# Scores on 32-row strips, weighted means on alternating column groups, and idle bf16 products between the steps

**Profiler page.** The page is one execution under the profiler, slowest core; times in us unless marked ns, Lnnn a source line. Parts: engine busy times, 40 slices in busy tenths (PEclk is TensorE's granted clock), DMA queues, the critical chain, the costliest instruction groups (busy, mean ns, idle before and its releaser), DMA issues.

```text
span 3232.6 us, 57960 instructions
## 1 busy us (share of the span) xinstructions
PE 2798.5 (87%) x19616; PEld 2362.2 (73%) x19616; DVE 1728.9 (53%) x5227; ACT 1010.9 (31%) x1887; POOL 1536.3 (48%) x1759
## 2 busy tenths in 40 slices
PE   4488998999999998999999899989959999999980
PEld 3377777777777777777777777777748888888870
DVE  3456666666666666666666666666622222212218
ACT  0033333333333333333333333333312222222210
POOL 1325555555455555455554555555534444444450
PEclk8779898888888888888888888888879999999995
DMA  6900000000000000000000000000022323333317
GB/s 185 223 9 12 12 14 16 9 9 10 11 13 13 10 9 10 9 13 7 7 8 8 10 10 7 8 8 8 11 59 78 92 79 86 88 88 94 88 49 199
DMA packets 161733, 135.90 MB, mean 42 GB/s; under 512 B 45974, under 2 KB 132692, under 8 KB 161704
## 3 DMA queue, kind: packets, MB, share of 16 engines
q1 hardware_dynamic: 67016, 80.24, 8.8%
q10 hardware_dynamic: 53184, 43.16, 5.3%
q0 software_dynamic: 41504, 12.13, 2.1%
HBM read 85.58 MB, written 71.29 MB: 49 GB/s over the span
## 4 chain that ended last, share of the span: by engine, by line
PE 48%; DVE 17%; issue 15%; POOL 8%; DMA 5%; ACT 4%; SPq 1%; DVEq 1%; POOLq 1%; ACTq 0%
PE ps L616 17%; PE ps L555 12%; POOL choice_y L1020 6%; PE ps L565 5%; DMA choice_y<-rt,eu 4%; PE ps L625 4%; PE ps L595 3%; DVE rt L1221 3%; PE ps L568 2%; DVE qkb L1229 2%; PE ps L542 2%; DVE qm L1274 2%; ACT qkb L828 1%; PE ps L604 1%; ACT qk L831 1%
## 5 line engine op out<-in xcount | busy, mean ns | idle before, releaser
L555 PE MATMUL ps<-qm,keys 128*82 128x164 f32 x4096 | 733.6, 333 | 81.0 <-DVE qm L1274 81.0
L555 PEld LDWEIGHTS ps<-qm,keys 128*82 128x82 f32 x4096 | 630.1, 169 | 115.7 <-issue 102.4
L787 ACT ACTIVATE big<-ps 82x656 f32<-82x656 f32 x512 | 363.2, 709 | 824.5 <-PE ps L555 824.5
L616 PE MATMUL ps<-big,va 82*32 82x164 f32 x4096 | 569.9, 326 | 0.0
L1020 POOL DMA_INDIRECT choice_y<-rt,eu x384 | 365.9, 953 | 404.8 <-DVE rt L1327 303.2
L1133 DVE TENSOR_REDUCE mx<-ps 82x4 f32<-82x656 f32 x512 | 411.7, 835 | 216.7 <-PE ps L595 209.9
L616 PEld LDWEIGHTS ps<-big,va 82*32 82x32 f32 x4096 | 374.6, 116 | 120.1 <-issue 6.5
L974 POOL DMA_INDIRECT slots_x<-x,scu x256 | 367.1, 1434 | 111.2 <-issue 111.2
L874 ACT ACTIVATE big<-ps,b1c 128x656 f32<-128x656 f32 x256 | 206.6, 807 | 557.5 <-PE ps L739 557.5
L750 PE MATMUL ps<-spare,big 128*128 128x128 f32 (+1 forms) x3072 | 365.2, 277 | 1.5 <-DVE rt L1327 1.5
L750 PEld LDWEIGHTS ps<-spare,big 128*128 128x128 f32 (+1 forms) x3072 | 335.1, 176 | 15.8 <-issue 1.7
(11 more groups left out here) (144 smaller groups left out, 3465.9 us busy)
## 6 DMA issues: line engine op xcount, KB each, us to landing
spare<-in_w SPq DMA_DIRECT2D x128, 256.0 KB, 2.6
slots_x<-zeros ACTq DMA_DIRECT2D x4, 5289.0 KB, 51.9
spare<-slots_x SPq DMA_DIRECT2D x64, 322.5 KB
choice_y<-zeros ACTq DMA_DIRECT2D x32, 328.0 KB
store<-in_x SPq DMA_DIRECT2D x64, 108.0 KB
choice_y<-rt,eu POOLq DMA_INDIRECT x384
big<-choice_y ACTq DMA_DIRECT2D x16, 320.0 KB
spare<-choice_y ACTq DMA_DIRECT2D x16, 320.0 KB
```

The lines of the kernel that those rows point to most:

```text
L555: ins = pe.matmul(bank(p, j, HALF, g * N, (g + 1) * N), keys[p][:, j, g, s * HALF:(s + 1) * HALF], qm[p][:, g, :], start=True, stop=True)
L616: ins = pe.matmul(ps[32 * j:32 * j + 32, 4 * p, g * N:(g + 1) * N], va[p][:, s, h, :], pT[p][:, s, 2 * j + g, :], start=(s == 0), stop=(s ...
L787: act.activation(pT[p][:, s, 4 * half:4 * half + 4, :].rearrange("p (b g) n -> p b (g n)", b=2), R[p][0:HALF, 2 * half:2 * half + 2, 0:2 * ...
```

**Starting point.**

| | before |
|---|---|
| time, median of 3 | 3235.61 us (3235.03 to 3241.51) |
| profiled execution | 3234.25 us, span 3232.6 us |
| TensorE (PE) matmuls | 2798.5 us, 87% |
| weight loads (PEld) | 2362.2 us, 73% |
| VectorE (DVE) | 1728.9 us, 53% |
| ScalarE (ACT) | 1010.9 us, 31% |
| GpSimd (POOL) | 1536.3 us, 48% |
| mean granted clock | 0.887 |

**Task.**

```python
# layer 0 (q and k also get a rotary embedding)
attn = softmax(einsum('bhqd,bhkd->bhqk', q, k) * SCALE, axis=-1)
out = einsum('bhqk,bhkd->bhqd', attn, v)
h = h + out.reshape(b, n, c) @ Wproj.T + bproj
# layer 1, on layernorm(x)
scores = einsum('bqhd,bkhd->bhqk', q, k) * dh ** (-0.5)
p = softmax(scores, axis=-1)
x = x + einsum('bhqk,bkhd->bqhd', p, v).reshape(B, S, H) @ wo
```

**Patch.** The f32 scores read the keys from the head's own 32 partitions, with no spread copy; in each call the products alternate between two strips. The weighted means of a call go over two heads, alternating between their two column groups. `keep_clock` issues bf16 products of 512 columns from a tile of zeros into bank 3, whose results nothing reads, at four places. The spread copies of ScalarE, their tile and their semaphores go, and the expert stage gets a tile `eT` of its own.

```diff
 scores:
                 if s == 0:
-                    pe.wait_ge(keys_ready[p], c2(n, a))
                     pe.wait_ge(qm_ready[p], c2(n, a))
...
                 for g in range(2):
                     for j in (2 * half, 2 * half + 1):
-                        ins = pe.matmul(bank(p, j, HALF, g * N, (g + 1) * N), keys[p][:, j, g, s * HALF:(s + 1) * HALF],
-                                        qm[p][:, g, :], start=True, stop=True)
+                        r = 32 * j
+                        ins = pe.matmul(bank(p, j, HALF, g * N, (g + 1) * N),
+                                        qk[p][r:r + 32, 2 + g, s * HALF:(s + 1) * HALF],
+                                        qm[p][r:r + 32, g, :], start=True, stop=True)
...
+            def keep_clock(p, count):
+                for i in range(count):
+                    pe.matmul(bank(p, 3, 128, 0, 512), idle[:, 0:128], idle[:, :], start=True, stop=True)
...
 weighted:
-                heads = ((0, 4, 1, 5), (2, 6), (3, 7))[part]
-                if part < 2:
-                    pe.wait_ge(exp_done[p], c8(n, a, 1, part))
-                for h in heads:
-                    j, g = h % 4, h // 4
+                pe.wait_ge(exp_done[p], c8(n, a, 1, part))
+                for g in range(2):
                     for s in range(2):
-                        ins = pe.matmul(ps[32 * j:32 * j + 32, 4 * p, g * N:(g + 1) * N], va[p][:, s, h, :],
-                                        pT[p][:, s, 2 * j + g, :], start=(s == 0), stop=(s == 1))
-                if part == 2:
+                        for j in (2 * part, 2 * part + 1):
+                            ins = pe.matmul(ps[32 * j:32 * j + 32, 4 * p, g * N:(g + 1) * N], va[p][:, s, 4 * g + j, :],
+                                            pT[p][:, s, 2 * j + g, :], start=(s == 0), stop=(s == 1))
+                if part == 1:
                     ins.then_inc(o_ps[p], 1)
...
 half of TensorE, la == 1:
                         scores(hp, ha, hn, 1, 1)
+                    keep_clock(lp, 3)
                     pe.wait_ge(xh_ready[lp], c2(lnum, 1))
                     turn(lp, 0, xh[lp], xT_ps[lp])
                     if heavy:
                         weighted(hp, ha, hn, 0)
                     project(lp, 1, lnum)
+                    keep_clock(lp, 3)
                     for s in range(2):
                         for i in range(2):
                             max_scores(lp, 1, lnum, s, i)
-                        if heavy:
-                            weighted(hp, ha, hn, 1 + s)
+                        if heavy and s == 0:
+                            weighted(hp, ha, hn, 1)
...
 la == 0:
                     if more:
+                        keep_clock(lp, 2)
                         pe.wait_ge(xh_ready[lp], c2(lnum, 0))
...
                         weighted(hp, ha, hn, 1)
-                        weighted(hp, ha, hn, 2)
 both:
+                if heavy:
+                    keep_clock(hp, 3)
                 if more:
                     max_turn(lp, la, lnum)
...
 ScalarE:
-            def spread_keys(p, a, n):
-                for j in range(4):
-                    ins = act.activation(keys[p][32 * j:32 * j + 32, j, :, :], qk[p][32 * j:32 * j + 32, 2:4, :], ACT.Identity)
-                ins.then_inc(keys_ready[p], 1)
```

More of the change, by code:

```diff
@@ L71, in program @@
         ident = sb("ident", [128, 128])
+        idle = sb("idle", [128, 512], BF16)
         trif = sb("trif", [HALF, HALF])
@@ L121, in program @@
         qkb = two("qkb", [128, 4, N], BF16)
-        keys = two("keys", [128, 4, 2, N])
+        eT = two("eT", [128, CAP])
         qm = two("qm", [128, 2, N])
@@ L185, in program @@
         eu = two("eu", [128, MAIN + 1], U32)
-        eT = [k[:, :, :, :].rearrange("p j g n -> p (j g n)")[:, 0:CAP] for k in keys]
         ey = [r[:, :, :].rearrange("p g n -> p (g n)")[:, 0:(MAIN + 1) * H].rearrange("p (c h) -> p c h", h=H) for r in rt]
@@ L241, in program @@
         qkb_ready = sems("qkb_ready")
-        keys_ready = sems("keys_ready")
         v_ready0 = sems("v_ready0")
@@ L840, in half @@
                 if la == 1:
-                    act.wait_ge(qk_copied[lp], lnum * 2 + 2)
-                    spread_keys(lp, 1, lnum)
                     if lp == 1:
@@ L847, in half @@
                         ).then_inc(choices_zeroed, 16)
-                elif more:
-                    act.wait_ge(qk_roped[lp], c1(lnum))
-                    spread_keys(lp, 0, lnum)
                 if heavy and ha == 0 and not first(hn) and la == 0:
@@ L1032, in _ @@
             dve.memset(allb[:, :], 1.0)
+            dve.memset(idle[:, :], 0.0)
             dve.memset(taken[0][:, :], 0.0).then_inc(taken_ready, 1)
@@ L1035, in _ @@
                 dve.memset(bank(p, 0, 128, 2 * N, 32 * BLOCKS), 1.0)
-                dve.memset(keys[p][:, :, :, :], 0.0)
                 dve.memset(mx[p][:, :, :], 0.0)
```

**Forecast.** TensorE, partly running slow, was taken to bound the attention stage; its work falls from 61 to about 44 us per four half-steps, but chains leave 54 to 55 of 67.6, saving 13 us times 32, 416 us: 2,815 us, range 2,690 to 2,960.

**Effect.** Change in run time: +6.6%.

The kernel became slower: 3452.5 us median (3448.5 to 3461.7, four runs) against 3238.56 us (3235.03 to 3244.71), a ratio of 1.066 with a 95% interval of 1.063 to 1.069. I had forecast 2,815 us.

The account below looks back on a forecast made before the run.

Parts of the forecast that it names:

- That f32 products on strips overlap: Attention stage, f32 scores, strips two at a time: warm scores from 0.17 to about 0.09 us each, some 9 us per four half-steps.
- That the cold stretches, 9 us per round, would be won back: Attention stage: behind each wait TensorE's clock is at its lower level; these stretches cost some 9 us per four half-steps.
- That TensorE's work falls to 44 us per round, level with VectorE, and 13 us are saved: Attention stage, per four half-steps: TensorE work from 61 to about 44 us; cross-engine chains leave 54 to 55 of 67.6 us.
- That the idle products add 6 us per round, mostly inside waits: Attention stage, TensorE: 28 idle products of 512 columns per four half-steps add 6 us, mostly inside waits.
- That the weighted means give 5 us per round: Attention stage, TensorE: weighted means already overlap partly, so the gain was taken as 5 us per four half-steps.
- That ScalarE's key copies were off the path: Attention stage: ScalarE loses its key copies, which were off the path; no saving was given for them.
- The rival I gave for slower: F32 strips do not overlap, weight loads serialise, clock still falls, idle products on path: 6 us times 32, about 3,420 us; chance 0.03.

**Why the prediction was wrong.**

**The main cause.** The f32 score products on 32-row strips made TensorE's clock fall. With the strips put alone into the kernel before, it took 3617.8 us against 3240.0 us, 378 us more. All of the change without the strips took 3111.9 us, and 3452.5 us with them. In the attention stage the mean granted clock went from 0.88 to 0.73 with the whole change, and from 0.87 to 0.64 with the strips alone, over the same 1,200 us window of each.

| | strips | new order of the means | idle products | median us | clock, 1,200 us of the stage |
|---|---|---|---|---|---|
| before | | | | 3240 | 0.87 |
| | | | x | 3175 | 0.99 |
| | | x | | 3091 | 0.88 |
| | | x | x | 3112 | 0.93 |
| | x | | | 3618 | 0.64 |
| | x | x | | 3409 | 0.66 |
| the change | x | x | x | 3453 | 0.73 |

("Strips" includes the loss of ScalarE's key copies. The kernel before took 3240 us beside the four variants that were run first and 3241 us beside the two with the new order and no strips. Strips with idle products and the old order were not run.)

**That f32 products on strips overlap: right.** The prediction took two strips at a time, 0.17 to 0.09 us for each score instruction at the upper level, and 9 us saved per round of four half-steps. Eight instructions on two strips took 0.79 us in place of 1.31 us there, 0.10 us each, and 1.39 us in place of 2.45 us at the lower level. Sixteen in a row, two calls on two strips each, took 0.81 us in place of 2.39 us, 2.95 times as fast. The scores' busy time fell from 734 to 429 us in spite of the slower clock, 9.5 us per round. The Trainium skill, "TensorE: Matmul & The Clock Gate", section "Measured speedup vs the span model", gives 3.07 times for four row tiles at 512 columns; the sixteen here come near it.

**That the cold stretches, 9 us per round, would be won back: this step failed.** The prediction held that behind each wait the clock is at its lower level, and its sum took the whole 9 us off TensorE's work: 61 less 9 for the strips, 9 for the cold stretches and 5 for the weighted means, plus 6 for the idle products, is 44. Nothing in the sum let the strips lower the clock. Measured, they did: the mean clock went from 0.88 to 0.73. With two levels of 1.00 and 0.50, that is an estimated 54% of the stage at the lower level in place of 24%, some 40 us of a round in place of 16 us.

The trace before already spoke against the reading that the waits of 0.68 us made the clock fall. Of two score calls behind the same wait of 0.68 us, one took 2.45 us (at 1244.27 us) and the other 1.31 us (at 1259.50 us). The clock of the slow one had fallen at 1240.4 us, 3.9 us ahead of it, in a stretch in which TensorE was busy throughout; just before stood bf16 products on strips, waits of 0.81 and 0.68 us, and weighted means in one column group.

The kernel with every score product on one strip settles that free time is not needed for the loss. There no two score products overlap. TensorE was busy 94% of the time (1,134 of 1,200 us), more than before (1,094), and the clock was 0.60 in place of 0.87. The Trainium skill, "TensorE: Matmul & The Clock Gate", section "What's actually happening", says that the clock is set by how busy TensorE has been recently. Read as the time in which a product runs, the two traces do not agree with it.

**What the slower clock cost.** In the profiled run of the kernel with the strips alone (3655 us, the slowest of its five), the scores gained 299 us. The weighted means, with unchanged code, went from 570 to 816 us, the first projections from 179 to 290 and the output products from 170 to 248: 435 us back from three groups whose code is that of before. TensorE's busy time rose by 274 us in all and its idle time by 147 us, together the 421 us by which that run's span grew. In the whole change it rose by 87 us and its idle time by 135 us, which is the span's 222 us.

**That TensorE's work falls to 44 us per round, level with VectorE, and 13 us are saved: wrong by the term of TensorE.** After the change TensorE was busy 2,022 of 2,347 us of the stage, 86%, or some 64 us of a round that had grown from 67.6 to about 74.5 us (67.6 and a 32nd of the 222 us). Its idle time grew too: ahead of the bf16 scores it rose from 105 to 194 us, of which 107 us were waits for the rotated queries and keys of VectorE (1.57 us in one step).

**That the idle products add 6 us per round, mostly inside waits: too low, and their worth depends on the rest.** Added alone to the kernel before they were busy 254 us, 7.9 us per round, and the kernel became 65 us faster, with the clock at 0.99. Beside the new order of the weighted means they cost 20 us. Beside the strips they lifted the clock from 0.66 to 0.73, were busy 334 us, 10.4 us per round, and cost 44 us. They could not make up for what the strips took away.

**That the weighted means give 5 us per round: too low alone, too high in the change.** The new order alone took them from 570 to 316 us, 7.9 us in each of 32 rounds, with the clock at 0.88 against 0.87, and saved 150 us of the kernel's time (3091.5 against 3241.4 us). It paid in all three comparisons that were run: also 63 us beside the idle products and 209 us beside the strips. In the whole change, at the lower clock, their busy time fell only to 462 us, 3.4 us per round.

**That ScalarE's key copies were off the path: consistent with the runs, not tested by itself.** ScalarE lost 241.5 us of copies in every kernel with strips, and all of these became slower. No run kept the copies beside the strips.

**The rival I gave for slower,** at 0.03, had the clock falling, but had f32 products not overlapping and the idle products as the price. That the time came out near its 3,420 us is for the most part luck: the products overlapped, and without the idle products the kernel still took 3408.5 us.

**What stays open.** The kernel with all score products on one strip shows that products over 32 rows bring the clock down where their duration stays the same. It does not separate the 32 rows from the alternation between products over 32 and over 128 rows, or from the values in the tiles. The weighted means use 82 rows and 32 columns, and two column groups in turn left the clock at 0.88; how columns count was not separated from the shorter time that these products take. Why the idle products save time alone but cost 20 us beside the new order was not traced to one wait.

**What to carry to other kernels.**

Packing small products into strips saves instruction time and can still lose, in a kernel in which TensorE's clock already falls in places: after such a change look first at the granted clock of the stage, and at the mean duration of products whose code did not change. A spread operand with zeros, so that each product runs over all 128 rows, can be worth its copies. Try the parts of a change one by one and together: here the new order of the weighted means alone was worth 150 us, the idle products alone 65 us but minus 20 us on top of it, and the strips took 341 us away from the two.

**What the runs showed of the hardware.**

- Score products over 32 rows went with a lower granted clock, at no less busy time. With TensorE busy 94% of the time, it was 0.60 when all scores ran on one 32-row strip; with scores over 128 rows, the spread keys zero outside each head's 32 rows, it was 0.87 at a busy share of 91%.
- Products whose operands are all zero can keep the clock up: 896 of them, beside scores over 128 rows, in the attention stage lifted it from 0.87 to 0.99.
- In the change, TensorE stayed at the lower level for more than 13 us (1412 to between 1425 and 1426 us) though busy almost throughout, with strip scores, output products, 82-row weighted means and three idle products; the clock rose at the end of the next projections over all 128 rows and columns.
- Weighted means on two column groups in turn took 1.31 us for sixteen instructions at the upper level, against 1.89 us when each head's four instructions followed one another. F32 scores took 0.79 us for eight on two strips and 0.81 us for sixteen on four, against 1.31 and 2.39 us over 128 rows.
